# Where the expert weights of a four-layer network are split into two half-precision parts

**Trace summary.** The page is one execution under the profiler, slowest core; times in us unless marked ns, Lnnn a source line. Parts: engine busy times, 40 slices in busy tenths (PEclk is TensorE's granted clock), DMA queues, the critical chain, the costliest instruction groups (busy, mean ns, idle before and its releaser), DMA issues.

```text
span 500.4 us, 11091 instructions; the slowest of 8 cores (495.1 to 500.4 us)
## 1 busy us (share of the span) xinstructions
PE 440.4 (88%) x4366; PEld 269.6 (54%) x4366; DVE 336.0 (67%) x749; ACT 312.5 (62%) x532; POOL 300.6 (60%) x233
## 2 busy tenths in 40 slices
PE   7899999777868999999999898778977899997786
PEld 6445555547623555555555467646654455555554
DVE  5699998159677656566655478635746999980475
ACT  7578999833524555465453635455675889997554
POOL 4999799428000987887797610031648997994034
PEclk9899999978998999999999999998998999999899
DMA  7300033040010000000000000001020001331000
GB/s 169 104 3 3 21 89 89 10 171 4 1 43 0 1 0 2 1 1 1 1 0 3 1 3 16 2 1 47 0 71 0 2 3 29 96 98 38 2 0 12
DMA packets 10793, 14.24 MB, mean 28 GB/s; under 512 B 3427, under 2 KB 5995, under 8 KB 10741
## 3 DMA queue, kind: packets, MB, share of 16 engines
q1 hardware_dynamic: 10437, 13.05, 9.1%
q10 hardware_dynamic: 304, 0.48, 0.5%
HBM read 13.39 MB, written 0.13 MB: 27 GB/s over the span
## 4 chain that ended last, share of the span: by engine, by line
PE 59%; DVE 18%; ACT 14%; issue 6%; POOL 1%; DMA 1%; PEld 0%; POOLq 0%; DVEq 0%; ACTq 0%; PEldq 0%
PE a_ps_o L1351 9%; PE a_ps_o L528 7%; PE a_ps_m L553 6%; PE a_ps_m L1362 5%; DVE a_mx L801 5%; ACT a_prob L684 4%; PE a_ps_s L1338 4%; PE a_ps_s L1339 4%; PE a_ps_s L508 3%; DVE a_mx L1519 3%; PE f_ps_g L2293 2%; PE f_ps_u L2293 2%; PE f_ps_t L159 2%; PE a_ps_w L1418 1%; PE f_ps_o L2293 1%
## 5 line engine op out<-in xcount | busy, mean ns | idle before, releaser
L801 DVE TENSOR_REDUCE a_mx<-a_ps_m 128x1 f32<-128x512 f32 x192 | 121.7, 684 | 21.8 <-PE a_ps_m L553 21.7
L684 ACT ACTIVATE a_prob<-a_ps_s 128x1024 f32<-128x1024 f32 (+1 forms) x112 | 103.9, 962 | 13.1 <-PE a_ps_s L508 9.0
L1519 DVE TENSOR_REDUCE a_mx<-a_ps_m 128x1 f32<-128x400 f32 (+1 forms) x128 | 68.7, 571 | 42.9 <-PE a_ps_m L1362 41.7
L1450 ACT ACTIVATE a_prob<-a_ps_s 128x1024 f32<-128x1024 f32 (+1 forms) x56 | 53.5, 961 | 49.2 <-PE a_ps_s L1339 48.8
L553 PE MATMUL a_ps_m<-a_k,a_q 64*128 64x512 f16 (+2 forms) x256 | 70.5, 339 | 5.2 <-DVE a_mx L801 1.8
L1645 POOL TENSOR_TENSOR a_sum_w<-a_sum_w,a_prob 128x1024 f32<-128x1024 f32 x29 | 68.1, 2350 | 5.5 <-ACT a_prob L1450 2.1
L508 PE MATMUL a_ps_s<-a_q,a_k 64*128 64x256 f16 (+1 forms) x416 | 52.0, 274 | 3.9 <-ACT a_q L717 2.3
L528 PE MATMUL a_ps_o<-a_prob,a_v 128*9 128x128 f32 (+1 forms) x1664 | 54.5, 273 | 0.0
L1351 PE MATMUL a_ps_o<-a_prob,ctx_v 128*64 128x256 f32 (+1 forms) x416 | 48.7, 383 | 0.0
L528 PEld LDWEIGHTS a_ps_o<-a_prob,a_v 128*9 128x9 f32 (+1 forms) x1664 | 40.7, 90 | 11.4 <-issue 10.2
L1641 POOL TENSOR_TENSOR a_sum_w<-a_prob 128x1024 f32<-128x1024 f32 x8 | 18.8, 2348 | 46.1 <-ACT a_prob L1450 46.1
(11 more groups left out here) (405 smaller groups left out, 829.6 us busy)
## 6 DMA issues: line engine op xcount, KB each, us to landing
a_raw_w<-in_f_wg SPq DMA_DIRECT2D x7, 256.0 KB, 5.4
a_raw_w<-in_f_wu SPq DMA_DIRECT2D x7, 256.0 KB, 3.1
a_raw_w<-in_f_wd SPq DMA_DIRECT2D x7, 256.0 KB, 3.1
weights<-in_f_we SPq DMA_DIRECT2D x1, 512.0 KB, 3.8
weights<-in_a_wq SPq DMA_DIRECT2D x1, 512.0 KB, 3.6
weights<-in_a_wk SPq DMA_DIRECT2D x1, 512.0 KB, 4.7
weights<-in_a_wv SPq DMA_DIRECT2D x1, 512.0 KB, 5.3
weights<-in_a_wo SPq DMA_DIRECT2D x1, 512.0 KB, 6.9
```

The costliest lines, as they stand in the source:

```text
L684: nc.scalar.activation(prob[0:n, m % PB, :, 0:width, :], op["slot"][0:n, :].rearrange("p (h c q) -> p h c q", h=2, q=P)[:, :, 0:width, :], ...
L801: nc.vector.reduce_max(mx[:, op["par"], op["j"], op["piece"]:op["piece"] + 1], bank[:, 0:n], AX.X).then_inc(mr, 1)
L1450: nc.scalar.activation(prob[0:n, m % PB, 0:width], ps_s[m % SB][0:n, 0:width], ACT.Exp).then_inc(ex, 1)
L1519: nc.vector.reduce_max(mx[:, op["q"], op["j"], op["piece"]:op["piece"] + 1], ps_m[(op["count"]["mm"] - 1) % MB][:, 0:n], AX.X).then_inc(mr, 1)
```

**Old kernel.**

- time, median of 3 runs: 505.11 us (504.84 to 505.29)
- the profiled execution: 502.2 us
- its span on the slowest core, core 1: 500.4 us
- spans of all cores: 495.1 to 500.4 us
- TensorE (PE) busy: 440.4 us, 88%
- VectorE (DVE) busy: 336.0 us, 67%
- ScalarE (ACT) busy: 312.5 us, 62%
- GpSimd (POOL) busy: 300.6 us, 60%
- granted TensorE clock, mean by core: 0.973 to 0.983 of full
- split jobs on ScalarE in a0, first and last start: 56.95 and 87.58 us
- split jobs on ScalarE in a3, first and last start: 418.10 and 448.73 us
- a1, from its normalisation to the next stage's: 140.8 to 300.4 us

**Task.**

```python
x = x + _L0_xattn_ref(_layernorm(x), ctx, ...)   # a0: 16 heads of 8
x = x + _L0_ffn_ref(_layernorm(x), ...)          # f0: heads mixed per token, 8 gated products
x = x + _L1_xattn_ref(_layernorm(x), ctx, ...)   # a1: 16 heads of 64
x = x + _L1_ffn_ref(_layernorm(x), ...)          # f1: ternary weights, convolution
x = x + _L2_xattn_ref(_layernorm(x), ctx, ...)   # a2: one head of 128
x = x + _L2_ffn_ref(_layernorm(x), ...)          # f2: 8 experts of 256
x = x + _L3_xattn_ref(_layernorm(x), ctx, ...)   # a3: 16 heads of 8
x = x + _L3_ffn_ref(_layernorm(x), ...)          # f3: 32 experts of 64 and 2 shared

# the experts of f2 (f3 is alike)
gate = _silu(jnp.einsum('td,edf->tef', xf, gate_w))
up = jnp.einsum('td,edf->tef', xf, up_w)
out = jnp.einsum('te,tef,efd->td', w, gate * up, down_w)
```

**Modification.** The 32 split jobs of f2 and f3 are now all done in a1, spread over its units up to five places before its last unit, and a0 and a3 have none. ScalarE makes the high part as before, and casts sel too. VectorE makes the low part in one `scalar_tensor_tensor` (scale and subtract), 1.3 places behind. GpSimd has no part in it. The two stages' weights no longer share tiles: each has its own, held from a1 until its stage ends.

```diff
-    def __init__(self, nc, g, stack, sem, name, w):
+    def __init__(self, nc, g, stack, sem, name, sources):
...
+        for stage, w in sources.items():
+            split = g.experts[stage]
+            for parts, n in zip([*split["w16"], [split["sel"]]], ("wg", "wu", "wd", "sel")):
+                rows_, chunks = w[n].shape[0], w[n].shape[1]
+                for k in range(self.PARTS):
+                    self.jobs.append((w[n], rows_, slice(k * chunks // self.PARTS, (k + 1) * chunks // self.PARTS), parts))
...
     def round(self, act, job):
         _, n, c, parts = self.jobs[job]
-        if self.by_scalar(job):
-
-            act.wait_ge(self.arrived[job % self.RAW], job // self.RAW * 16 + 16)
+
+        act.wait_ge(self.arrived[job % self.RAW], job // self.RAW * 16 + 16)
+        if self.in_two(job):
             self.nc.scalar.activation(parts[0][0:n, c, :], self.staged(job), ACT.Copy, scale=WEIGHT_SCALE).then_inc(self.rounded, 1)
-
-    def rest(self, pool, job):
+        else:
+            self.nc.scalar.activation(parts[0][0:n, c, :], self.staged(job), ACT.Copy).then_inc(self.low[job % self.RAW], 1)
+
+    def rest(self, dve, job):
         _, n, c, parts = self.jobs[job]
...
-        if len(parts) == 1:
-            self.nc.gpsimd.tensor_copy(parts[0][0:n, c, :], raw).then_inc(self.low[job % self.RAW], 1)
-            return
...
-        self.nc.gpsimd.tensor_scalar(raw, raw, WEIGHT_SCALE, None, ALU.mult).then_inc(self.scaled, 1)
-
-        pool.wait_ge(self.scaled, len(before) + 1)
-        self.nc.gpsimd.tensor_tensor(parts[1][:, c, :], raw, parts[0][:, c, :], ALU.subtract).then_inc(self.low[job % self.RAW], 1)
+        if self.in_two(job):
+
+            dve.wait_ge(self.rounded, sum(self.in_two(k) for k in range(job + 1)))
+            self.nc.vector.scalar_tensor_tensor(parts[1][0:n, c, :], self.staged(job), WEIGHT_SCALE, parts[0][0:n, c, :],
+                                                ALU.mult, ALU.subtract).then_inc(self.low[job % self.RAW], 1)
...
# small_attention (a0 and a3)
-        timed += [(KT * (2.95 + 5 * k / len(split.jobs)), dict(kind="E", job=k)) for k in range(len(split.jobs))]
...
# folded_attention (a1)
+        split = ExpertSplit(nc, g, c, sem, name, experts)
...
+        for k in range(len(split.jobs)):
+            place = 1 + (last - 5) * k / len(split.jobs)
+            timed += [(place, dict(kind="E", job=k)), (place + 1.3, dict(kind="EL", job=k))]
...
+            split.load(sp)
...
+                elif k == "E":
+                    split.round(act, op["job"])
...
+                elif k == "EL":
+                    split.rest(dve, op["job"])
...
# network
+            g.experts[n] = dict(w16=[[room(f"{k}_{h}", a[n][k].shape) for h in range(2)] for k in ("wg", "wu", "wd")], sel=room("sel", a[n]["sel"].shape))
```

More of the change, by code:

```diff
@@ L215, in __init__ @@
         self.jobs = []
[L216 to L222, removed]
+        for stage, w in sources.items():
[4 more added lines that the diff above has]
+                    self.jobs.append((w[n], rows_, slice(k * chunks // self.PARTS, (k + 1) * chunks // self.PARTS), parts))
+        self.arrived, self.low = ([sem(f"e_{n}{k}") for k in range(self.RAW)] for n in ("arrived", "low"))
+        self.rounded = sem("e_rounded")
     def staged(self, job):
@@ L226, in staged, with in_two @@
         return self.raw[job % self.RAW][0:n, 0:c.stop - c.start, :]
+    def in_two(self, job):
+        return len(self.jobs[job][3]) == 2
     def load(self, sp):
@@ L249, in round @@
+        if self.in_two(job):
             self.nc.scalar.activation(parts[0][0:n, c, :], self.staged(job), ACT.Copy, scale=WEIGHT_SCALE).then_inc(self.rounded, 1)
-    def rest(self, pool, job):
+        else:
+            self.nc.scalar.activation(parts[0][0:n, c, :], self.staged(job), ACT.Copy).then_inc(self.low[job % self.RAW], 1)
+    def rest(self, dve, job):
         _, n, c, parts = self.jobs[job]
-        raw = self.staged(job)
-        if not self.by_scalar(job):
-            pool.wait_ge(self.arrived[job % self.RAW], job // self.RAW * 16 + 16)
-        if len(parts) == 1:
-            self.nc.gpsimd.tensor_copy(parts[0][0:n, c, :], raw).then_inc(self.low[job % self.RAW], 1)
-            return
[L260 to L267, removed]
-        self.nc.gpsimd.tensor_scalar(raw, raw, WEIGHT_SCALE, None, ALU.mult).then_inc(self.scaled, 1)
-        pool.wait_ge(self.scaled, len(before) + 1)
-        self.nc.gpsimd.tensor_tensor(parts[1][:, c, :], raw, parts[0][:, c, :], ALU.subtract).then_inc(self.low[job % self.RAW], 1)
@@ L274, in small_attention, with finish @@
-def small_attention(nc, g, name, w, ahead, scale, experts, first=None):
+        if self.in_two(job):
+            dve.wait_ge(self.rounded, sum(self.in_two(k) for k in range(job + 1)))
+            self.nc.vector.scalar_tensor_tensor(parts[1][0:n, c, :], self.staged(job), WEIGHT_SCALE, parts[0][0:n, c, :],
+                                                ALU.mult, ALU.subtract).then_inc(self.low[job % self.RAW], 1)
+    def finish(self, dve):
+        for k in range(self.RAW):
+            dve.wait_ge(self.low[k], len(self.jobs[k::self.RAW]))
@@ L279, in small_attention @@
+def small_attention(nc, g, name, w, ahead, scale, first=None):
     H, DH, HG, W = 16, 8, 4, 32
@@ L309, in small_attention @@
         warm = sb("warm", [P, 2])
-        split = ExpertSplit(nc, g, c, sem, name, experts)
         stage = sb("stage", [DC, LK]) if first else None
@@ L374, in small_attention @@
         timed.append((4, dict(kind="B")))
-        timed += [(KT * (2.95 + 5 * k / len(split.jobs)), dict(kind="E", job=k)) for k in range(len(split.jobs))]
         incs = {"S": dict(qk=1, ex=1), "PV": dict(pv=1), "M": dict(mm=1, mr=1), "MF": dict(nm=1), "K": {}, "K0": {}, "KD": {}, "KW": {}, "WS": {}, "V": {}, "QA": {},
                 "Q1": dict(mj=1, mf=1), "QD": {}, "Q2": dict(mj=1, mf=1),
-                "A": dict(ac=1), "TA": {}, "T": dict(mj=1, mf=1, rc=1), "W": dict(mj=1, mf=1), "O": dict(mj=1, mf=1), "B": {}, "E": {}}
+                "A": dict(ac=1), "TA": {}, "T": dict(mj=1, mf=1, rc=1), "W": dict(mj=1, mf=1), "O": dict(mj=1, mf=1), "B": {}}
         plan = Plan(timed, incs, dict(qk=0, ex=0, pv=PB, mm=0, mr=0, nm=0, mj=0, mf=1, ac=0, rc=0))
@@ L433, in _ @@
             ahead.load(sp)
-            split.load(sp)
             if first:
@@ L719, in emit @@
                     r.then_inc(mf, 1)
-                elif k == "E":
-                    split.round(act, op["job"])
                 elif k == "A":
@@ L898, in emit @@
                     nc.gpsimd.tensor_tensor(k16[:, op["g"], c0:c0 + n], kf[:, i, 0:n], kneg[:, 0:n], ALU.add).then_inc(kc, 1)
-                elif k == "E":
-                    split.rest(pool, op["job"])
             plan.run(emit)
-            split.finish(pool)
 def wide_attention(nc, g, name, w, ahead, H, HG, DH, scale, combined, biased):
@@ L1224, in _, with folded_attention @@
             plan.run(emit)
-def folded_attention(nc, g, name, w, ahead, scale):
+def folded_attention(nc, g, name, w, ahead, scale, experts):
     H, HG = 16, 2
@@ L1290, in folded_attention @@
         timed += [(last - 1.2 + 0.3 * (3 * k + step), dict(kind="WT", k=k, step=step)) for k in range(2) for step in range(3)]
-        incs = {"WA": {}, "WM": dict(mj=1, mf=1), "WT": {}, "S": dict(qk=1, ex=1), "PV": dict(pv=1), "M": dict(mm=1, mr=1), "MF": dict(nm=1),
+        for k in range(len(split.jobs)):
+            place = 1 + (last - 5) * k / len(split.jobs)
+            timed += [(place, dict(kind="E", job=k)), (place + 1.3, dict(kind="EL", job=k))]
+        incs = {"E": {}, "EL": {}, "WA": {}, "WM": dict(mj=1, mf=1), "WT": {}, "S": dict(qk=1, ex=1), "PV": dict(pv=1), "M": dict(mm=1, mr=1), "MF": dict(nm=1),
                 "Q1": dict(mj=1, mf=HG, qc=2 * HG), "Q1D": {}, "Q2": dict(mj=1, mf=1), "A": dict(ac=1),
@@ L1626, in _ @@
             plan.run(emit)
+            split.finish(dve)
             dve.wait_ge(tail_added, HG * QT)
@@ L2257, in expert_ffn @@
         pb = lambda n, s, d=F32: c.enter_context(nc.psum_tensor(f"{name}_{n}", s, d))
-        w16, sel = g.experts["w16"], g.experts["sel"][0:2 * NX, 0:NC, :]
+        w16, sel = g.experts[name]["w16"], g.experts[name]["sel"]
         z16 = [sb(f"z{h}", [P, S], F16) for h in range(2)]
@@ L2577, in network, with experts_held @@
         g.conv = dict(wb=[sb(f"conv_wb{k}", [P, CONV_WIDTH], BF16) for k in range(2)], wmean=sb("conv_wmean", [P, 2]))
-        chunks = max(a[n]["wg"].shape[1] for n in ("f2", "f3"))
-        g.experts = dict(w16=[[sb(f"f_w{k}_{h}", [P, chunks, P], F16) for h in range(2)] for k in range(3)],
-                         sel=sb("f_sel", [max(a[n]["sel"].shape[0] for n in ("f2", "f3")), chunks, P], F16))
+        g.experts, held = {}, {}
+        def experts_held(n):
+            held[n] = ExitStack()
+            room = lambda k, shape: held[n].enter_context(nc.sbuf_tensor(f"{n}_{k}", shape, F16))
```

(14 more changed lines are left out.)

**Estimate beforehand.** The prediction took VectorE's reductions to set the small-head period and TensorE to limit the sixteen-head attention. From 505.1 us, less 0.9 in the small-head attentions, plus 1.8 in the sixteen-head one: 506.0 us, between 503.7 and 508.6.

**After the run.** Change in run time: +3.6%.

The kernel with the change takes 523.12 us (median of 4 runs), the kernel before beside it 504.98 us; the ratio is 1.0361, 95% interval 1.0327 to 1.0396, so about 18 us slower. (Runs in which one half of the chip's cores showed a lower granted clock are left out of the ratios, and where a stage is measured in such a run, the other half is used.)

The account below looks back on a forecast made before the run.

Parts of the forecast that it names:

- the work added to the sixteen-head attention: Sixteen-head attention: added ScalarE copies and VectorE subtractions fit by sum but hold TensorE up; 1 to 3 us, 1.8 likeliest.
- the price of a subtraction: Sixteen-head attention, VectorE: one subtraction estimated at 0.68 us, like a 512-column reduction; 24 make 16 us, with 49 us idle.
- the cost of order: Sixteen-head attention: where reductions stand back to back, a subtraction delays TensorE by about its length; 5 x 0.5 is 2.5 us.
- That gain: First layer's small-head attention: removing ScalarE's copies shortens only the last period, 9.10 against 8.68 us; about 0.4 us back.
- the prediction's other side: New jobs fall into sixteen-head idle gaps, both small-head attentions shed ScalarE's backlog; near 503.8 us; faster by over 0.2%: 0.26.
- GpSimd's share: Both small-head attentions: GpSimd's part of the split jobs lies on no path; removing it only grows its idle time.
- the size that was forecast: Last layer's attention: same jobs in the same places as the first, so another 0.4 to 0.5 us gained.

**Why the prediction was wrong.**

The forecast was 506.0 us, between 503.7 and 508.6, with 1 to 3 us for the work added to the sixteen-head attention. The kernel took 523.1 us, 18 us more than before, and that stage alone grew by 19.1 us.

**The main cause.** VectorE's new subtraction reads two operands from SBUF, and in the sixteen-head attention GpSimd is at the same time adding up exponentials, 2.35 us at a time, reading SBUF too. The two don't run together: a subtraction that needs 0.68 us alone lasted 1.2 to 1.4 us in the median and up to 2.45 us. With its work cut to one column it still lasted up to 2.09 us on the slowest core and ended with the add that it had met. With the same columns read by a one-input instruction instead, all 24 lasted 0.68 to 0.82 us and the stage fell from 178.8 to 165.6 us; with GpSimd's adds replaced by fills that read nothing, the two-input subtractions were back at 0.68 us and the stage at 165.6 us as well. So 13.2 of the 19.1 us that the stage grew come from this exclusion. The Trainium skill says it in "SBUF — State Buffer", section "Who interferes with whom": a DVE instruction with two SBUF inputs contends with a GpSimd instruction that reads SBUF, and not with one that only writes. The runs here agree on both halves, 2.45 us beside adds and at most 0.83 us beside fills.

**How a wait of VectorE became time.** VectorE works in order, and behind each subtraction stand the reductions that free the two banks of maxima. After the 2.45 us subtraction TensorE stood still for 2.08 us, and then its 512-column products took 0.63 instead of 0.38 us, and started 0.42 instead of 0.21 us apart, at the 1.2 instead of the 2.4 GHz level. On the slowest core the stage grew by 20.9 us: TensorE idle 12.0 us more, and 8.9 us more busy on the same products at a mean granted clock of 0.94 instead of 0.99. Of these 8.9 us at most 7.0 follow the waits, by an estimate from the 44 us in the middle of the stage whose mean granted clock was 0.84 there and 1.00 before; on five of the eight cores it was 0.92, so at most 3.5 us. With the one-input instruction in place of the subtraction the clock stayed at 1.00 there on all cores. The rest of the longer busy time is not traced to the waits. The Trainium skill names the two levels, 1.2 and 2.4 GHz, in "TensorE: Matmul & The Clock Gate", section "What's actually happening", and the distance of the starts, 0.42 against 0.21 us, agrees.

**The step that failed: the price of a subtraction.** The prediction took 0.68 us from a reduction of 512 columns. That reduction reads one operand from PSUM; the subtraction reads two from SBUF. Alone it does cost 0.68 us, so the length was right, but the price was taken where no GpSimd instruction could hold it up. The row of the kernel before that the prediction used for TensorE's share has GpSimd busy 96.77 of 120 us in that stage, and no use was made of it. The price was to be seen there, too: at the end of the stage VectorE's own add of two SBUF tiles lasted 2.51 us beside a GpSimd add, and the next of the same shape 1.22 us without one. The first lasted 2.51 or 2.52 us on all eight cores.

**A second step was mis-sized: the cost of order.** For a fifth of the 24 subtractions the prediction guessed that TensorE is held up by about their own length. It put that at 5 x 0.5 us, though the length it used was 0.68 us, and then took 1.8 us as likeliest without a reason for going lower. Measured without any contention, VectorE's 24 steps of 0.68 us cost 4.3 us, ScalarE's copies 0.7 to 1.4 us, and the loads and bare steps 0.9 us: 5.9 us together. That both engines had room by the sum of their work was true, since VectorE had 49 us idle, and did not help: in a stage where TensorE works 97% of the time, idle time of an in-order engine that feeds it through two banks is slack only in the gaps where it falls.

**What held, and what came out right by luck.** In the first small-head attention VectorE's reductions do set the period, 8.68 us with and without split jobs, and the 98% busy ScalarE was no limit: taking 7.5 us of copies away left the period as it was and shortened the last one alone. That gain was mis-sized. The prediction took 9.10 less 8.68, about 0.4 us, but the last period fell to 8.21 us, so by 0.9 us, on every core. This is the part of the prediction's other side, a backlog shed in the last unit, that came true. The 0.46 us by which the last boundary came earlier on the slowest core looks like the forecast by luck, as its first boundary had come 0.43 us later.

That GpSimd's share lay on no path fits the unchanged period, but no run took it away alone. In the last layer's attention the last period fell by 1.0 us, and 0.5 us of it, the size that was forecast, shows at the stage's end in the run that keeps only the copies in the sixteen-head attention (VectorE's steps cut to one column and one input): 97.7 us on five of eight cores, against 98.2 to 98.3 us on six cores before. Where the other half went was not traced. In the kernel after, this gain is buried: that stage took 99.5 to 100.0 us on all cores, at granted clocks of 0.81 and 0.87 in its first 21 us on one core that had 1.00 there before. Two cores of the kernel before also had 99.8 and 99.9 us, so this level is not new. Why it came on all cores after the change was not tested. The kernel with only loads and one-column steps was not faster than before (ratio 1.0007), and its last attention took 100.1 us in the median, 1.8 us more than before, against the 0.9 us gained in the first.

**What to carry to other kernels.**

Before work is moved to VectorE, look at what GpSimd does in that stretch: an instruction with two SBUF operands waits for the end of the running GpSimd instruction that reads SBUF, and one column waits as well as 512. Price it with the length of GpSimd's instructions, not with its own; one SBUF operand, a GpSimd instruction that only writes, or a stretch without GpSimd, costs only its length on VectorE. An engine at 98% is not the limit until the period says so, and moving its work into a stage where TensorE is at 97% must be counted as waits, and as the clock that falls after them.

**What the runs showed of the hardware.**

- A two-input VectorE instruction on one element per partition took 0.15 us outside GpSimd's adds and up to 2.09 us beside a 2.35 us GpSimd add on the slowest core, ending with it. The wait is shown as VectorE's busy time, not as idle time, and no row of VectorE's waits in that stage names GpSimd. The sign of it is one shape with many durations, 0.68 to 2.45 us here.
- The exclusion goes both ways: a GpSimd add started beside the subtraction took 2.74 instead of 2.35 us; the mean of these adds rose from 2.35 to 2.46 us.
- VectorE instructions with one operand in PSUM and one in SBUF were not stretched: the additions of the attention output to x kept a mean of 0.34 us before and after, and the differences of 64x256 elements 0.42 us. On core 1 after the change, 20 of 28 and 9 of 16 of them began during a GpSimd add, and none lasted over 0.35 and 0.43 us. The first kind is a `scalar_tensor_tensor` like the subtraction, so it is the place of the operands that counts and not the operation.
- After a TensorE wait of 2.08 us, products of 512 columns took 0.63 instead of 0.38 us; the granted clock over the 17 us around them was 0.80.
